# Routing in short steps, one turn and one bias product a phase, and core tokens a phase later, in a two-layer graph and expert kernel

## The edit

The routing functions of VectorE (`gate`, `route`, `rank_scores`) become short steps that the table places one by one, and so do the parts of the norms. `weigh` signals and waits for each of its two blocks. The routing rows of both blocks of a phase are turned by one transpose of 64 columns, and one product with a block-diagonal bias tile replaces two; in layer 1 rows and biases are split into high and low parts for it, where they were plain float32. Layer 1's core tokens are gathered in its third phase. The biases come in a load of their own, early; the four tables are drawn up anew, and 12 of the 60 warm-up products go.

```diff
-WARM = 36
+WARM = 14
...
 PE_PLACES = [
-    ("idle", 4, -1), ("agg0", 0, -1), ("idle", 6, -1), ("hid0", 0, -1), ("agg0", 1, -1), ("x1", 0, -1),
-    ("agg0", 2, -1), ("agg0", 3, -1), ("idle", 10, -1), ("hid0", 1, -1), ("idle", 2, -1), ("xt", 0, -1),
-    ("idle", 2, -1), ("x1", 1, -1), ("score", 0, 2), ("hid0", 2, 2), ("rows", 0, 11), ("x1", 2, 13), ("hid0", 3, 19),
...
-    ("rows", 7, 183),
+    ("idle", 7, -1), ("agg0", 0, -1), ("idle", 6, -1), ("hid0", 0, -1), ("idle", 6, -1), ("x1", 0, -1),
+    ("idle", 12, -1), ("agg0", 1, -1), ("agg0", 2, -1), ("xt", 0, -1), ("idle", 3, -1), ("agg0", 3, -1),
+    ("score", 0, -1), ("hid0", 1, 2), ("x1", 1, 14), ("rows", 0, 14), ("hid0", 2, 25), ("xt", 1, 30), ("x1", 2, 30),
...
+    ("agg1", 0, 109), ("xt", 4, 109), ("score", 4, 113), ("hid1", 0, 113), ("hid1", 1, 113), ("supp_t", 0, 117),
+    ("rows", 4, 122), ("supp", 0, 122), ("xt", 5, 123), ("conv", 0, 124), ("score", 5, 125), ("fuse", 0, 127),
+    ("rows", 5, 142), ("xt", 6, 144), ("score", 6, 148), ("rows", 6, 167), ("xt", 7, 169), ("score", 7, 173),
+    ("rows", 7, 190),
...
@@ phase_x
-            return x3c[:, :, :] if m == 1 else x3n[:, 0:2, :] if m == 0 else x3n[:, gs(m - 1), :]
+            return x3c[:, :, :] if m == 2 else x3n[:, gs((0, 1, None, 2)[m]), :]
...
@@ sync
             load_w1(0)
+            sp.dma_start(biases[:, :], a["biases"]).then_inc(s["biases_loaded"], 16)
...
@@ rows_copy (ScalarE)
-                    ins = copy(rows_t1[:, m * W:(m + 1) * W], pc[0:ROWS, 0:W])
+                    ins = copy(rows_t1[:, m, :], pc[0:2 * ROWS, 0:P])
...
@@ weigh (VectorE)
-                if not new:
-                    dve.wait_ge(s["weighed"], u)
...
                 for b in range(2):
                     g = 2 * (p % GROUPS) + b
+                    if not new:
+                        dve.wait_ge(s["weighed"], 2 * u - 1 + b)
...
-                last.then_inc(s["weighed"], 1)
+                    last.then_inc(s["weighed"], 1)
...
+            def rows_hi(m):
+                to = gs(m)
+                dve.wait_ge(s["weights_done"], m + 1)
+                V.tensor_copy(rows_part[:, to, 0:E], rows1[:, to, 0:E])
+                V.tensor_copy(rows_part[:, to, 2 * E:3 * E], rows1[:, to, 0:E]).then_inc(s["rows_hi_done"], 1)
+
+            def rows_lo(m):
+                to = gs(m)
+                dve.wait_ge(s["rows_hi_done"], m + 1)
+                V.tensor_tensor(rows_part[:, to, E:2 * E], rows1[:, to, 0:E], rows_part[:, to, 0:E].bitcast(F32),
+                                ALU.subtract).then_inc(s["rows_done"], 1)
...
@@ bias_mm (TensorE)
-                for b in range(2):
-                    at = slice((p % GROUPS) * W + b * P, (p % GROUPS) * W + (b + 1) * P)
-                    if p < GROUPS:
-                        last = mm(y_at(u)[:, b * P:(b + 1) * P], rows_t0[:, at], e0_b2[0:ROWS, :],
-                                  start=True, stop=True)
-                    else:
-                        last = mm(y_at(u)[:, b * P:(b + 1) * P], rows_t1[:, at], e_b2[0:ROWS, 1, :],
-                                  start=True, stop=True)
+                rows_t, e_b2_ = (rows_t0, e0_b2) if p < GROUPS else (rows_t1, e1_b2)
+                last = mm(y_at(u), rows_t[:, p % GROUPS, :], e_b2_[:, :], start=True, stop=True)
...
@@ rows_mm (TensorE)
-                for b in range(2):
-                    if i < GROUPS:
-                        dst = pc[0:ROWS, 0:P].bitcast(BF16)[:, b * P:(b + 1) * P]
-                        last = nc.tensor.transpose(dst, rows0[:, 2 * i + b, :], identb)
-                    else:
-                        last = nc.tensor.transpose(pc[0:ROWS, b * P:(b + 1) * P],
-                                                   rows1[:, 2 * (i - GROUPS) + b, :], ident[:, :])
+                both = gs(i % GROUPS)
+                if i < GROUPS:
+                    last = nc.tensor.transpose(pc[0:2 * ROWS, 0:P // 2].bitcast(BF16),
+                                               rows0[:, both, :].rearrange("p b e -> p (b e)"), identb)
+                else:
+                    last = nc.tensor.transpose(pc[0:2 * ROWS, 0:P],
+                                               rows_part[:, both, :].bitcast(F32).rearrange("p b e -> p (b e)"),
+                                               ident[:, :])
```

More of the change, by code:

```diff
@@ L93 @@
 ]
 ACT_PLACES = [
[L95 to L99, removed]
@@ L100 @@
-    ("rows", 4, 49), ("conv", 0, 49), ("xt", 5, 57), ("rows", 5, 66), ("xt", 6, 68), ("rows", 6, 81), ("xt", 7, 83),
-    ("rows", 7, 91),
[3 rows of a table added]
+    ("rows", 1, 24), ("xt", 2, 29), ("rows", 2, 40), ("split", 5, 41), ("xt", 3, 41), ("block_tok", 0, 51),
+    ("rows", 3, 51), ("xt", 4, 53), ("agg1", 0, 55), ("hid1", 0, 56), ("hid1", 1, 56), ("supp_t", 0, 58),
+    ("rows", 4, 59), ("supp", 0, 60), ("xt", 5, 60), ("conv", 0, 61), ("rows", 5, 70), ("xt", 6, 71), ("rows", 6, 83),
+    ("xt", 7, 84), ("rows", 7, 95),
@@ L102 @@
 ]
 DVE_PLACES = [
[11 rows of a table removed]
[4 rows of a table added]
+    ("split", 0, -1), ("score_b", 0, -1), ("score", 0, -1), ("top", 0, -1), ("reach", 0, -1), ("rank", 0, -1),
+    ("order", 0, -1), ("sort", 0, -1), ("split", 1, -1), ("mask", 0, -1), ("split", 2, 1), ("b2", 0, 1),
+    ("split", 3, 3), ("x1", 1, 3), ("stats1", 1, 3), ("mom1", 1, 4), ("var1", 1, 4), ("norm1", 1, 5), ("xt", 1, 5),
+    ("x1", 2, 5), ("score_b", 1, 6), ("fuse_w", 0, 6), ("score", 1, 6), ("top", 1, 6), ("reach", 1, 6),
+    ("rank", 1, 6), ("order", 1, 6), ("sort", 1, 6), ("mask", 1, 7), ("stats1", 2, 7), ("mom1", 2, 7), ("var1", 2, 7),
@@ new lines @@
+    ("block", 0, 10), ("x1", 3, 12), ("norm1", 2, 12), ("xt", 2, 14), ("stats1", 3, 14), ("mom1", 3, 16),
+    ("score_b", 2, 16), ("score", 2, 16), ("top", 2, 17), ("reach", 2, 17), ("stats2", 0, 17), ("stats3", 0, 17),
+    ("rank", 2, 17), ("order", 2, 17), ("sort", 2, 17), ("var1", 3, 17), ("block_scale", 0, 17), ("mask", 2, 17),
+    ("norm1", 3, 17), ("xt", 3, 20), ("block_turn", 0, 20), ("mom2", 0, 20), ("b2_late", 0, 21), ("score_b", 3, 21),
+    ("score", 3, 22), ("top", 3, 22), ("mom3", 0, 22), ("var2", 0, 23), ("split", 4, 23), ("split", 5, 23),
@@ new lines @@
+    ("reach", 3, 23), ("rank", 3, 25), ("order", 3, 25), ("norm2", 0, 25), ("sort", 3, 25), ("mask", 3, 26),
+    ("var3", 0, 26), ("stats3", 1, 26), ("mom3", 1, 26), ("norm3", 0, 26), ("xt", 4, 26), ("var3", 1, 26),
+    ("fuse_w_end", 0, 27), ("score", 4, 27), ("top", 4, 27), ("hid1", 0, 27), ("hid1", 1, 27), ("reach", 4, 27),
+    ("rank", 4, 29), ("order", 4, 29), ("sort", 4, 29), ("choose", 0, 29), ("soften", 0, 29), ("norm3", 1, 30),
+    ("pick", 0, 30), ("weights", 0, 31), ("rows_hi", 0, 31), ("rows_lo", 0, 31), ("xt", 5, 33), ("conv", 0, 33),
@@ new lines @@
+    ("score", 5, 33), ("top", 5, 33), ("reach", 5, 33), ("rank", 5, 33), ("order", 5, 33), ("sort", 5, 33),
+    ("choose", 1, 34), ("x3c", 0, 34), ("soften", 1, 34), ("stats3", 2, 34), ("pick", 1, 34), ("mom3", 2, 34),
+    ("var3", 2, 35), ("weights", 1, 35), ("rows_hi", 1, 36), ("stats3", 3, 37), ("norm3", 2, 37), ("rows_lo", 1, 37),
+    ("mom3", 3, 40), ("xt", 6, 42), ("score", 6, 44), ("top", 6, 44), ("reach", 6, 45), ("rank", 6, 46),
+    ("var3", 3, 46), ("order", 6, 46), ("sort", 6, 47), ("choose", 2, 48), ("soften", 2, 49), ("pick", 2, 50),
@@ L122 @@
+    ("route", 0, 0), ("route", 1, 0), ("tokens", 0, 0), ("rstd3", 2, 0), ("tokens", 1, 0), ("route", 2, 0),
+    ("tokens", 2, 0), ("rstd3", 3, 0), ("tokens", 3, 0), ("route", 3, 0),
 ]
@@ L174, in program @@
         late_in = sb("late_in", [P, sum(size(shape) for shape in LATE.values())])
-        v = {**views(tiny, TINY), **views(small, SMALL), **views(middle, MIDDLE), **views(late_in, LATE)}
+        biases = sb("biases", [2 * ROWS, sum(size(shape) for shape in BIASES.values())])
+        v = {**views(tiny, TINY), **views(biases, BIASES), **views(small, SMALL), **views(middle, MIDDLE), **views(late_in, LATE)}
         g0_b1, g0_b2 = v["g0_b1"], v["g0_b2"]
@@ L196, in program @@
         e1_w2 = sb("e1_w2", [P, C1 * P])
[L197 to L201, removed]
+        b2_part = sb("b2_part", [2 * ROWS, 2, W], BF16)
+        b2_rest = sb("b2_rest", [2 * ROWS, W])
+        e0_b2 = sb("e0_b2", [2 * ROWS, W], BF16)
+        e1_b2_hi = sb("e1_b2_hi", [2 * ROWS, W], F32R)
+        e1_b2 = sb("e1_b2", [2 * ROWS, W], F32R)
         fuse = sb("fuse", [P, 2, P])
@@ L245, in program @@
         rows1 = sb("rows1", [P, B, ROWS])
-        rows_t0 = sb("rows_t0", [ROWS, B * P], BF16)
-        rows_t1 = sb("rows_t1", [ROWS, B * P])
+        rows_part = sb("rows_part", [P, B, ROWS], F32R)
+        rows_t0 = sb("rows_t0", [2 * ROWS, GROUPS, P], BF16)
+        rows_t1 = sb("rows_t1", [2 * ROWS, GROUPS, P], F32R)
         hid = sb("hid", [P, H_RING, W])
@@ L387, in _ @@
             for m in range(GROUPS):
[L388 to L391, removed]
+                for b in range(2):
+                    sp.wait_ge(s["weighed"], 2 * UNITS * (GROUPS + m + 1) - 1 + b)
```

(108 more changed lines are left out.)

107 lines of the change are left out of this document (51 added, 56 removed), and 26 rows, old and new, of tables (ACT_PLACES, DVE_PLACES, PE_PLACES, POOL_PLACES).

## The computation

```python
x = x + L0_gnn(layernorm(x), adj)      # x: (64, 128, 128), adj: (64, 128, 128)
x = x + L0_ffn(layernorm(x))
x = x + L1_gnn(layernorm(x), adj)      # 5 node groups within the first 25 tokens
x = x + L1_ffn(layernorm(x))

def L0_gnn(x, adj):
    h = (1 + eps) * x + adj @ x
    return relu(h @ W1 + b1) @ W2 + b2                 # 128 -> 256 -> 128

def L0_ffn(x):                                         # 8 experts, 128 -> 256 -> 128
    mask = one_hot(top_k(x @ Wg + bg, 2)).sum(-2)
    y = gelu(x @ W1[e] + b1[e]) @ W2[e] + b2[e]        # for every e
    return sum_e mask[..., e] * y

def L1_gnn(x, adj):
    for g, idx in enumerate(GROUPS):                   # 25, 9, 7, 6 and 6 nodes
        h = graph_conv(x[:, idx], adj[:, idx][:, :, idx], W1[g], b1[g])   # relu(norm_adj @ x W + b)
        fused[:, idx] += softmax(fusion_w)[g] * graph_conv(h, ..., W2[g], b2[g])
    return fused

def L1_ffn(x):                                         # 8 experts, 128 -> 128 -> 128
    rw, re = top_k(softmax(x @ router_w.T), 2); combine = rw / rw.sum(-1) at re
    return x + sum_e combine[..., e] * (gelu(x @ w1[e] + b1[e]) @ w2[e] + b2[e])
```

## Baseline

| | before |
|---|---|
| median of 3 runs | 128.0 us (127.64 to 128.15) |
| the profiled execution's own time | 127.36 us |
| its span on the slowest core | 125.6 us (the eight cores: 124.7 to 125.6) |
| PE, TensorE matmul | 119.9 us busy, 96% |
| PEld, TensorE weight load | 113.4 us, 90% |
| DVE, VectorE | 95.7 us, 76% |
| ACT, ScalarE | 61.1 us, 49% |
| POOL, GpSimd | 21.7 us, 17% |
| chain that ended last | PE 78%, DVE 7%, DMA 5%, SP's queue 4%, issue 2%, POOL 2% |
| granted TensorE clock | full in all 40 slices |

### One profiled run, no edit

One profiled execution on the slowest core, in us unless ns is written; L12 is line 12 of the kernel. 1 busy time (PEld: TensorE's weight loads), 2 busy tenths in 40 slices (PEclk: granted clock), 3 DMA queues, 4 the chain that ended last, 5 costly groups with the idle time before them and its releaser, 6 DMA issues.

```text
span 125.6 us, 2874 instructions; the slowest of 8 cores (124.7 to 125.6 us)
## 1 busy us (share of the span) xinstructions
PE 119.9 (96%) x972; PEld 113.4 (90%) x972; DVE 95.7 (76%) x395; ACT 61.1 (49%) x146; POOL 21.7 (17%) x37
## 2 busy tenths in 40 slices
PE   6999989999999999999999999999999999999790
PEld 4799979998999999999989999999999997999680
DVE  0675878999699869896667775977788878978982
ACT  4005647656545475457526364563574553654430
POOL 4424521600050000222000100462020002004000
PEclk9999999999999999999999999999999999999999
DMA  3799999830000000000000000000000100100101
GB/s 94 179 279 294 294 343 316 297 127 5 3 0 0 0 5 0 0 3 0 5 0 0 0 5 0 0 0 3 0 8 0 42 5 0 42 0 3 42 5 42
DMA packets 5486, 7.66 MB, mean 61 GB/s; under 512 B 736, under 2 KB 3552, under 8 KB 5344
## 3 DMA queue, kind: packets, MB, share of 16 engines
q1 hardware_dynamic: 5184, 7.35, 19.6%
q10 hardware_dynamic: 288, 0.12, 0.4%
HBM read 6.95 MB, written 0.52 MB: 60 GB/s over the span
## 4 chain that ended last, share of the span: by engine, by line
PE 78%; DVE 7%; DMA 5%; SPq 4%; issue 2%; POOL 2%; DVEq 0%; POOLq 0%
PE y L869 33%; PE z L847 9%; PE z L849 9%; PE z L848 9%; DMA x_res<-in_early 5%; PE pa L920 2%; PE pa L1004 2%; DVE x_out L577 2%; PE pc L933 2%; PE y L886 2%; SPq L348 1%; SPq L342 1%; PE pc L945 1%; PE pc L957 1%; PE pb L995 1%
## 5 line engine op out<-in xcount | busy, mean ns | idle before, releaser
L869 PE MATMUL y<-e_w,hid 128*128 128x128 f32 x384 | 54.1, 277 | 0.0
L869 PEld LDWEIGHTS y<-e_w,hid 128*128 128x128 f32 x384 | 48.2, 191 | 1.1 <-DVE x_out L569 0.2
L409 ACT ACTIVATE hid<-z,small 128x256 f32<-128x256 f32 x64 | 28.3, 471 | 27.2 <-PE z L849 27.0
L847 PE MATMUL z<-xt_hi,w_hi 128*128 128x256 f32 x96 | 33.5, 349 | 0.0
L849 PE MATMUL z<-xt_hi,w_lo 128*128 128x256 f32 x96 | 27.2, 283 | 0.0
L848 PE MATMUL z<-xt_lo,w_hi 128*128 128x256 f32 x96 | 27.0, 281 | 0.0
L409 ACT ACTIVATE hid<-z,late_in 128x256 f32<-128x256 f32 x32 | 15.0, 473 | 13.5 <-PE z L849 13.4
L577 DVE SCALAR_TENSOR_TENSOR x_out<-y,rows,x_out 128x128 f32<-128x128 f32 x56 | 17.0, 346 | 3.3 <-PE y L869 2.6
L847 PEld LDWEIGHTS z<-xt_hi,w_hi 128*128 128x128 f32 x96 | 18.3, 191 | 0.5
L848 PEld LDWEIGHTS z<-xt_lo,w_hi 128*128 128x128 f32 x96 | 18.3, 191 | 0.1
L849 PEld LDWEIGHTS z<-xt_hi,w_lo 128*128 128x128 f32 x96 | 18.1, 188 | 0.0
(11 more groups left out here) (150 smaller groups left out, 160.3 us busy)
## 6 DMA issues: line engine op xcount, KB each, us to landing
stage<-in_e_w SPq DMA_DIRECT2D x6, 256.0 KB, 8.7
e_w<-in_e_w SPq DMA_DIRECT2D x6, 256.0 KB, 8.7
late_in<-in_late SPq DMA_DIRECT2D x1, 1412.0 KB, 12.9
x_in<-in_early SPq DMA_DIRECT2D x4, 128.0 KB, 4.6
adj<-in_early SPq DMA_DIRECT2D x4, 128.0 KB, 5.2
out_x<-x_out SPq DMA_DIRECT2D x8, 64.0 KB, 1.6
x_res<-in_early SPq DMA_DIRECT2D x3, 128.0 KB, 6.2
middle<-in_middle SPq DMA_DIRECT2D x1, 262.5 KB, 9.4
```

The costliest lines, as they stand in the source:

```text
L409: nc.scalar.activation(hid[:, c % H_RING, :], z_at(c), ACT.Gelu, bias=bias)\
L847: mm(z_at(c), w1_hi[:, at], xt_hi[:, p, :], start=True, stop=False)
L869: last = mm(y_at(u)[:, b * P:(b + 1) * P], hid[:, (c - halves + 1 + k) % H_RING, b * P:(b + 1) * P], w2[:, t * P:(t + 1) * P], start=(k == ...
```

## Timing with the edit

The edit saved 3.1% of the run time.

The kernel after took 124.01 us (median of 4 runs, 123.74 to 124.03) against 127.91 us before (4 runs): a ratio of 0.969 with a 95% interval of 0.9666 to 0.9715, or 3.9 us less. The profiled execution of the slowest core spans 121.9 us where it was 125.6. Two of the runs further on, one of the old products in the new routing (143.73 us) and one of the new routing in one piece (132.83 us), fell in a slow state with cores at a lower granted clock, and medians, ratios and intervals leave such runs out.

A forecast was written before the change was run, and what follows sets the result against it. The prediction took TensorE to bound the kernel from about 18 us on. Its terms, -3.3 (products, turns) - 1.3 (opening) - 0.4 (steps, late turn) + 1.0 (waits) = -4.0 us, gave 124.0 us, 122.0 to 126.2 us in 8 of 10 cases.

The forecast's parts named there:

- TensorE work that goes away should shorten the kernel, as long as VectorE keeps up.: Whole kernel from about 18 us on: TensorE is the bound, so removing its work saves time; products and turns 3.3 us.
- The finer steps as a small help.: Layer 1: finer steps fill VectorE's gaps, the later last turn removes about half of TensorE's 0.9 us idle; 0.4 us gained.
- VectorE's additions: Twelve small VectorE operations of about 0.17 us for the split rows; with denser graph products, about 1 us of new waits.
- 0.5 us a phase for layer 1's bias product: Layer 1: one pass of 64 split-format rows instead of four records saves 0.5 us a phase, 2.0 us for four.
- 0.1 us a phase for layer 0's bias product: Layer 0: two bf16 products become one, saving about 0.1 us a phase, 0.4 us together.
- 0.9 us for the turns (transposes) of the routing rows: All eight phases: one turn for both blocks halves the 0.22 us a phase, saving 0.9 us.
- The opening, 1.3 us: Before the first expert product: fewer warm-ups and first graphs ahead bring it some 3 us forward; 1.3 us kept.
- 1 us of new waits in layer 1's graph products: Layer 1: VectorE's additions and the denser chain of graph products take back about 1 us in new waits.

The follow-up runs named there:

- the old products in the new routing: The kernel after with layer 1's two plain float32 bias products and two turns a phase, without the twelve small VectorE operations: 126.13 us, ratio to the kernel before 0.9883.
- the new routing in one piece: The kernel after with the routing steps of the last two phases each put behind one another, no weighing between: 129.23 us, ratio to the kernel before 1.014.

## Afterwards

### Why the prediction was right, and which of its steps were not

The forecast of 124.0 us fits the 124.01 us measured, but several of its terms were wrong and the errors cancelled, so the closeness is luck. The main cause of the measured gain lies in layer 1, 3.0 us of the 3.5 us by which the last product came earlier (33.61 to 30.61 us from its first product to its last). It is VectorE's routing cut into short steps with weighing between them (about 1.5 us, together with the weighing block by block and the later core tokens), and bias products and turns of the routing rows that are cheaper (about 1.5 us), which paid only with that routing. The other gain is all that stands ahead of layer 1, 0.5 us net on the slowest core, of which shorter turns are 0.3; it comes with fewer warm-up products and with the first pair's steps put ahead of the others' on VectorE.

- **"TensorE work that goes away should shorten the kernel, as long as VectorE keeps up."** The condition was named, and with the old routing it failed. The new bias products and turns, with the small operations that they need, put alone into the kernel before left it at 127.75 us (ratio 1.000): TensorE waited 2.3 instead of 0.9 us for the routing chain of VectorE, which stands in one piece and which the small operations lengthened from 2.6 to 3.1 and from 3.0 to 3.5 us in the last two phases. A TensorE that is busy 96% of the span was still held by another engine: its long waits in layer 1 were few (1.36 us in two places), but freed work flowed right into them. In the new routing the same products were worth 1.5 us of layer 1: with the old ones it took 32.08 instead of 30.61 us, and the kernel 126.13 us.
- **The finer steps as a small help.** I gave them and the later last turn 0.4 us together, and expected VectorE's additions to cost. In its place: routing steps, weighing and places with the old products shortened layer 1 by 1.5 us (33.61 to 32.08), and the new kernel with two of its routings in one piece each needed 34.24 us there, with two waits of TensorE for weighing, 3.1 us together. The place of the turn alone was worth less than nothing: moved in the kernel before, it made it slower (128.50 us), because TensorE then stopped 1.1 us for a result buffer instead. That VectorE would be close to its limit was right (28.33 of 30.72 us busy); that it would cost TensorE time was right for the old routing and wrong for the new one.
- **0.5 us a phase for layer 1's bias product.** The mechanism held, the size was off: 0.64 to 0.31 us, so 0.33 us a phase and 1.3 us in all, not 2.0. What stands around it did not get cheaper: the record ahead of it takes 0.21 us to the next start instead of 0.12, and the first one behind it 0.21 instead of 0.11, with either product. The Trainium skill, "TensorEngine Tiling (Array Packing)", section "Key Properties", says that changing the tiling mode drains TensorE. By that rule a product of 64 rows between products of 128 pays at both ends whatever its length, and the trace agrees with its two longer steps, though no run here varies the rows alone.
- **0.1 us a phase for layer 0's bias product.** Wrong, it gained nothing: two bf16 products of 128 columns took 0.21 us, one of 256 columns takes 0.21 us.
- **0.9 us for the turns (transposes) of the routing rows.** Mis-sized: all of them went from 1.70 to 1.06 us. In layer 0 two turns cost 0.22 and one 0.17 us.
- **The opening, 1.3 us.** The direction held, the size was off. The first expert product came 1.9 us earlier on the slowest core, not 3. TensorE waits 0.9 us for norms there, behind the fourth pair's input that lands at 11.8 us; but on the two cores that don't wait it came 2.3 and 2.4 us earlier, so the wait is only part of it. Work of about 1.2 us net moved behind it, and 0.5 us stayed over both stretches. Fewer warm-up products and the new order need each other. With 22 warm-up products put back, the kernel took 126.25 us. Taken out of the kernel before, they made it slower (128.24 us): VectorE's list there keeps the first pair's addition behind the norms of all four pairs, so it started at 12.8 us on the median core where it had at 12.6, and TensorE fell idle for 1.3 to 2.3 us instead. In the new order that addition starts at 10.0 us. On the slowest core of that kernel TensorE's products also ran at the 1.2 GHz level, 0.213 us for 128 columns instead of 0.112, until 12.6 us. No run moves that entry of VectorE's list alone.
- **1 us of new waits in layer 1's graph products.** This failed. No wait over 0.3 us stands there; the graph products' steps rose by about 0.5 us together (turning 0.36 to 0.53, aggregation 0.67 to 0.86, hidden layer 2.30 to 2.47 us).

Added up, the 3.5 us of the trace are 1.5 us of products and turns in layer 1, 1.5 us of routing, weighing and places there, and 0.5 us ahead of it. The forecast had 3.3 us for products and turns, 0.4 less 1.0 us for steps and waits, and 1.3 us for the opening. What the move of the core tokens into the third phase did is open. In both kernels the graph products stand in layer 0's stretch, and the kernel before had no long wait of TensorE in them; the stretch is 1.4 us longer, of which work moved from the opening is 1.2. That argues against a gain of its own, but no run shows it.

### What to carry to other kernels

An engine that is busy nearly all the time can still be paced by a long serial chain elsewhere; work taken off it turns into waiting until the chain is cut. With a ring of three result buffers, a 3 us chain on the engine that empties it was too long here: put its steps between the emptying ones, where they also wait less for one another. Look at the combination too, since here two parts that gained nothing alone (cheaper products, fewer warm-up products) were worth 1.5 us of layer 1 and 2.2 us of the kernel on top of the rest.

### What the runs showed of the hardware that was not expected

- One bf16 product of 64 rows and 256 columns costs TensorE as much, 0.21 us, as two of 32 rows and 128 columns, when full 128-row products stand on both sides; the record ahead takes 0.21 instead of 0.12 us and the first record behind 0.21 instead of 0.11 us in either case.
- In the opening TensorE's products ran at the 1.2 GHz level (0.213 us for 256 bf16 columns, 0.109 at 2.4 GHz) while the printed granted clock was 1.00. With a gap of 1.8 us behind 18 warm-up products they stayed there until 12.6 us on the slowest core, while on four other cores with gaps of 1.4 to 1.8 us the products behind the gap took 0.11 us; in the kernel after, with 21 warm-up products and no such gap, the second record of the first aggregation already took a step of 0.112 us at 5.9 us.
- On VectorE an operation of 16 elements a partition (`exceeds`, `ranked`, `order`) takes 0.20 to 0.21 us to the next start when the one right behind needs its result, and 0.08 to 0.09 us when it doesn't. Weighing two units behind one another, each block of 128 elements, cost 0.38 us at the seam when the second waited for all of the first, and 0.26 us when it waited for the same block alone.
